# Reordering chunk ends in a two-row delta-rule scan, and a nine-third period in the attention behind it

## The diff under test

In the head scan, row 0's `changes` and `states` of a chunk come before row 1's last weighting, and row 1's come inside the next chunk's first slot. The outputs of both rows come behind the next chunk's first residual products and inputs, and ScalarE copies y in the next chunk's second round, no longer in `settled`. TensorE's `means` follow the residual product of a slot, ahead of its inputs, with the share of that slot and not of the next. The final check's reductions that need no `checked` signal come first. In the second stage, ATT has a distance of 56 thirds, not 54, and PERIOD is 9, not 8.

```diff
--- before.py
+++ after.py
@@ -473,9 +473,11 @@
             nc.scalar.activation(junk[b][:, 1], dw[b], ACT.Square, accum_out=change[:, t:t + 1])
             nc.scalar.activation(junk[b][:, 2], w[b][:, (n * R + REFINE) % 2], ACT.Square, accum_out=size[:, t:t + 1]
                                  ).then_inc(checked[b], 1)
+
+        def keep_y(n, b):
             for other in range(B):
                 act.wait_ge(y_full[other], n + 1)
-            nc.scalar.activation(keep["y"][:, t], py[b], ACT.Copy).then_inc(y_out[b], 1)
+            nc.scalar.activation(keep["y"][:, b * NC + n], py[b], ACT.Copy).then_inc(y_out[b], 1)
 
         for h in range(FROM, 0):
             inputs(h)
@@ -486,6 +488,9 @@
                 for b in range(B):
                     h = 2 * (n * R + r) + b
                     surprise(n, r, b)
+                    if (r, b) == (1, 0) and n:
+                        keep_y(n - 1, 0)
+                        keep_y(n - 1, 1)
                     inputs(h)
                     if r == 0 and n:
                         settled(n - 1, b)
@@ -496,6 +501,8 @@
                     casts(h)
         for b in range(B):
             settled(HC - 1, b)
+        for b in range(B):
+            keep_y(HC - 1, b)
 
     @block.tensor
     def _(pe):
@@ -625,7 +632,7 @@
                     products(u, (i - 26) // 2)
 
         def means(h):
-            for n in share(h + 1, STEPS):
+            for n in share(h, STEPS):
                 q, step = ternary_step(n)
                 if step < 2:
                     mean(q, step)
@@ -668,24 +675,31 @@
             nc.tensor.matmul(py[b], at_chunk(scan, "kqT", t)[:, 2], state[b][:, n % 2], start=False, stop=True).then_inc(y_full[b], 1)
 
         for h in range(FROM, 0):
+            means(h)
             inputs(h)
-            means(h)
         pe.wait_ge(ready, 2)
         for n in range(HC):
             for r in range(R):
                 for b in range(B):
                     h = 2 * (n * R + r) + b
                     residual(n, r, b)
+                    means(h)
                     inputs(h)
                     if late_section(h)[1] == 0:
                         section_row(late_section(h)[0])
                     if late_section(h)[1] == 2:
                         section_columns(late_section(h)[0])
-                    means(h)
-            for b in range(B):
-                states(n, b)
-            for b in range(B):
-                outputs(n, b)
+                    if r == 0 and n:
+                        if b == 0:
+                            states(n - 1, 1)
+                        else:
+                            outputs(n - 1, 0)
+                            outputs(n - 1, 1)
+                if r == R - 1:
+                    states(n, 0)
+        states(HC - 1, 1)
+        for b in range(B):
+            outputs(HC - 1, b)
         pe.wait_ge(ok_ready, 1)
         nc.tensor.transpose(pm[0][0:1, 0:P], okp[:, 3:4], ident[:]).then_inc(ok_t, 1)
 
@@ -949,6 +963,9 @@
                 residual(n, r, 0)
                 inputs(h)
                 late(h)
+                if r == 0 and n:
+                    changes(n - 1, 1)
+                    states(n - 1, 1)
                 residual(n, r, 1)
                 weighted(n, r, 0)
                 inputs(h + 1)
@@ -956,21 +973,24 @@
                 for at in (h, h + 1):
                     if late_section(at)[1] == 3:
                         section(late_section(at)[0])
+                if r == R - 1:
+                    changes(n, 0)
+                    states(n, 0)
                 weighted(n, r, 1)
-            for b in range(B):
-                changes(n, b)
-                states(n, b)
+        changes(HC - 1, 1)
+        states(HC - 1, 1)
+        dve.wait_ge(w_steps, WSTEPS * PAIRS)
+        c.did(nc.vector.tensor_reduce(bmax[:, 2:3], wsmax[:], AX.X, ALU.max))
+        c.did(nc.vector.tensor_reduce(okp[:, 1:2], span[:], AX.X, ALU.max))
+        c.settle()
+        c.did(nc.vector.tensor_scalar(okp[:, 2:3], okp[:, 1:2], SPAN, None, ALU.is_le))
         for b in range(B):
             dve.wait_ge(checked[b], HC)
         c.settle()
         halves = [a[:].rearrange("p (b n) -> p b n", b=B)[:, :, 0:HC] for a in (size, change)]
         c.link(nc.vector.scalar_tensor_tensor(okt.rearrange("p (b n) -> p b n", b=B), halves[0], SETTLED, halves[1],
                                               ALU.mult, ALU.is_ge))
-        c.did(nc.vector.tensor_reduce(okp[:, 0:1], okt, AX.X, ALU.min))
-        dve.wait_ge(w_steps, WSTEPS * PAIRS)
-        c.did(nc.vector.tensor_reduce(bmax[:, 2:3], wsmax[:], AX.X, ALU.max))
-        c.link(nc.vector.tensor_reduce(okp[:, 1:2], span[:], AX.X, ALU.max))
-        c.link(nc.vector.tensor_scalar(okp[:, 2:3], okp[:, 1:2], SPAN, None, ALU.is_le))
+        c.link(nc.vector.tensor_reduce(okp[:, 0:1], okt, AX.X, ALU.min))
         nc.vector.tensor_tensor(okp[:, 3:4], okp[:, 0:1], okp[:, 2:3], ALU.mult).then_inc(ok_ready, 1)
         dve.wait_ge(ok_t, 1)
         c.link(nc.vector.tensor_reduce(okrow[:, 0:1], pm[0][0:1, 0:P], AX.X, ALU.min))
@@ -1190,12 +1210,12 @@
     ADDS = M0 - 2
 
     PREP = (None, 26, 74, 122, 179, 201, 245, 278)
-    ATT = [54 + 54 * i for i in range(NG)]
+    ATT = [54 + 56 * i for i in range(NG)]
     SUMS = [3 * M0 * (i + 1) + 1 for i in range(NG)]
     SPLIT = M0 + 1
     CODES_FROM, CODES_TILES = SPLIT, 22
     BOUND = 3 * (CODES_FROM + CODES_TILES) + 3
-    PERIOD, FIRST = 8, 11
+    PERIOD, FIRST = 9, 11
 
     MIXES = (((0, 0),), ((0, 1),), ((0, 2), (1, 0)), ((0, 3), (1, 1), (2, 0)), ((1, 2), (1, 3), (2, 1)), ((2, 2), (2, 3)))
     mix_no = {m: n for n, m in enumerate(sum(MIXES, ()))}
```

## What the kernel has to compute

```python
# layer 0 attention: per time step
pred = q_t @ H;  err = sum((v_t - pred) ** 2);  surprise = sigmoid(err)
delta = outer(k_t, v_t - k_t @ H)
H = a_t * H + (1 - a_t) * surprise * delta
y_t = q_t @ H
# layer 0 feed-forward: ternary_quant scales each group of 64 weights by the mean of |w|
h = silu(gate) * up;  out = rms_norm(h) @ ternary(w_proj).T
# layer 1 attention: xk, xv, xr mix each position with the one before it
k, v, r = xk @ Wk.T, xv @ Wv.T, sigmoid(xr @ Wr.T)
out = (r * wkv_scan(time_decay, time_first, k, v)) @ Wo.T
# every part: x = x + gate * part(layernorm(x) * (1 + c) + s)
```

## The kernel as it stood

| | |
|---|---|
| time, median of 3 | 1250.74 us (1248.6 to 1251.97) |
| profiled execution | 1256.34 us, span 1254.3 us |
| TensorE matmul busy | 1113.4 us (89%) |
| VectorE busy | 872.1 us (70%) |
| ScalarE busy | 529.6 us (42%) |
| granted TensorE clock, mean | 0.907 |
| granted clock, 106 to 120 us | 0.51 |
| granted clock, 880 to 1030 us | 0.99 |

### One profiled run, no edit

How to read it: one execution, slowest core, us unless ns; L and a number is a source line. 1 busy time by engine, 2 the same in 40 slices (tenths; PEclk the granted TensorE clock), 3 DMA queues, 4 the chain that set the end, 5 groups by cost and what they waited for, 6 DMA issues and landing times. The chain is left out here.

```text
span 1254.3 us, 13092 instructions
## 1 busy us (share of the span) xinstructions
PE 1113.4 (89%) x4385; PEld 554.6 (44%) x4432; DVE 872.1 (70%) x1602; ACT 529.6 (42%) x1102; POOL 169.5 (14%) x143
## 2 busy tenths in 40 slices
PE   7888878669998889998889889999997999989997
PEld 6546643444453444344344344444443444434443
DVE  4786765446675778888579778478795687864554
ACT  3555644235552456345155353255532353521421
POOL 3100000011120312112012130121211000100100
PEclk9756677559998999898899989999999999989999
DMA  8410110403240043223221001113020011100000
GB/s 258 168 51 34 51 34 17 168 8 111 68 118 0 25 143 96 80 63 110 60 72 56 17 26 59 34 45 104 26 67 0 1 59 42 34 34 1 1 34 34
DMA packets 47523, 75.55 MB, mean 60 GB/s; under 512 B 8320, under 2 KB 16000, under 8 KB 47328
## 3 DMA queue, kind: packets, MB, share of 16 engines
q1 hardware_dynamic: 47168, 74.62, 18.8%
q0 software_dynamic: 288, 0.09, 0.2%
HBM read 66.16 MB, written 8.54 MB: 60 GB/s over the span
## 5 line engine op out<-in xcount | busy, mean ns | idle before, releaser
L1462 PE MATMUL g_g<-h,wt 128*128 128x512 f16 x1728 | 399.7, 380 | 7.8 <-DVE hid L1744 2.4
L1462 PEld LDWEIGHTS g_g<-h,wt 128*128 128x128 bf16 (+1 forms) x1728 | 167.6, 98 | 224.5 <-issue 32.2
L1476 PE MATMUL g_d<-wt,parts 128*128 128x512 bf16 (+1 forms) x831 | 202.6, 384 | 10.3 <-DVE tmp L1574 3.5
L1385 PE MATMUL g_o<-shared 128*128 128x512 f32 x384 | 182.6, 619 | 16.2 <-ACT hf L1954 9.3
L2051 ACT ACTIVATE parts<-hid 128x512 f16<-128x512 f32 x108 | 68.0, 629 | 298.2 <-DVE hid L1744 292.8
L1737 DVE SCALAR_TENSOR_TENSOR hid<-th,g_g 128x512 f32<-128x512 f32 x108 | 73.5, 681 | 158.9 <-ACT th L2044 158.9
L1476 PEld LDWEIGHTS g_d<-wt,parts 128*128 128x128 f16 x864 | 83.7, 99 | 119.0 <-issue 20.3
L2161 POOL TENSOR_TENSOR acc<-acc,sqh 128x512 f32<-128x512 f32 x52 | 76.7, 1475 | 328.4 <-ACT sqh L2057 328.4
L1385 PEld LDWEIGHTS g_o<-shared 128*128 128x128 f32 x384 | 75.2, 199 | 100.8 <-issue 73.8
L1749 DVE TENSOR_TENSOR parts<-hid,parts 128x512 f16<-128x512 f32 x108 | 85.9, 795 | 31.8 <-ACT parts L2051 31.6
L1394 PE MATMUL g_o<-shared 128*128 128x512 f32 x128 | 64.2, 649 | 10.2 <-DVE shared L1821 5.2
(11 more groups left out here) (315 smaller groups left out, 1590.5 us busy)
## 6 DMA issues: line engine op xcount, KB each, us to landing
shared<-in_w SPq DMA_DIRECT2D x48, 256.0 KB, 2.7
x<-in_codes SPq DMA_DIRECT2D x32, 264.0 KB, 3.2
w_raw<-in_wt SPq DMA_DIRECT2D x16, 512.0 KB, 3.7
x<-in_wmod SPq DMA_DIRECT2D x7, 1024.0 KB, 5.2
wmod<-in_wmod SPq DMA_DIRECT2D x5, 1024.0 KB, 10.1
codes_f<-x SPq DMA_DIRECT2D x32, 132.0 KB, 1.7
gates<-in_x SPq DMA_DIRECT2D x4, 1024.0 KB, 8.2
x<-in_x SPq DMA_DIRECT2D x4, 1024.0 KB, 5.8
```

Of the source, the lines that this page charges most:

```text
L1385: mm = nc.tensor.matmul(dst[:], w1[:, n % 4, k], xmix[:, w, k], start=(k == 0), stop=(k == KD - 1))
L1462: mm = nc.tensor.matmul(pg[i][:], wide[:, k, o:o + P], h16[f % 2][:, s, k], start=(s == 0 and k == 0), stop=(s == 1 and k == KD - 1))
L1476: mm = nc.tensor.matmul(pd[j][:], parts16[:, t % 3, s, j * P:(j + 1) * P], wd[:, m, :], start=(m == 0 and s == 0), stop=(done and s == 1))
```

## A guess before measuring

The head was taken as bound by a short TensorE-VectorE chain, with TensorE the limit beside the projection. Terms 5 + 1.5 + 2 + 1 = 9.5 us, taken as 8, gave 1243 us, range 1235 to 1250.

## On the chip

Faster: a run takes 2.4% less time than it did.

| | before | after |
|---|---|---|
| time, median | 1249.67 us (4 runs) | 1221.20 us (4 runs, 1214.54 to 1222.45) |
| ratio to before | | 0.9764, 95% interval 0.9735 to 0.9792 |
| profiled execution | 1256.34 us, span 1254.3 us | 1222.45 us, span 1220.3 us |
| TensorE matmul busy | 1113.4 us | 1099.1 us |
| VectorE busy | 872.1 us | 872.3 us |

A forecast was written before the change was run, and what follows sets the result against it.

The forecast's parts named there:

- the chunk boundaries: Head scan: outputs moved behind the next chunk's first products; 1 us at the first boundary, 2 us at each other, 5 us.
- the end of the stage: Head scan's end: copies of y behind the checks cut VectorE's wait by about 2 us, of which 1.5 us gets through.
- the means: Head scan: means asked for behind their slot's residual product no longer stall 11.4 us; a fifth counted, 2 us.
- the 24.9 us: Head scan: VectorE's waiting for residual products, taken as showing room for the gain from the means.
- the 1.5 us taken off for slack: Head scan: states and products interleave on a chain with little slack, so the 9.5 us sum was taken as 8.
- the term for the second stage: Second stage: period nine mends the output projection's 5.2 us wait for the last product; counted 1 us.
- the 9.3 us of waits for `hf` at the first mixes: Second stage: waits at the first mixes, 9.3 us, which the forecast said would stay.
- The way to the slower side: Second stage: later attention blocks collide with second-layer norms and stores, about 12 us of TensorE stalls, 1255 us; slower: 0.06.

## Afterwards

### Why the forecast missed

The main cause of the measured gain is the second attention's new grid in the second stage: its feature blocks follow each other every nine thirds of a tile, not eight, and its groups 56 thirds apart, not 54. It shortened the stretch of the attention blocks from 667.8 to 641.0 us, 26.8 us, while the reordering of the head scan gave 7.2 us. With the head's reordering alone the kernel took 1245.8 us, and with everything 1221.2 us; 1243 us were forecast for everything, with a range of 1235 to 1250.

**The head was sized about right, partly by luck.** The forecast had 8.5 us in three terms for the head (5 us at the chunk boundaries, 1.5 us at the end of the stage, 2 us for the means) and took 1.5 us off the whole because the reordered chain has little slack, which leaves about 7 us. The profile shows 7.2 us and the head alone measured 6.4 us by the medians. VectorE's subtractions show that the step from a chunk's last one to row 0's second round in the next got shorter by 0.8, 3.5 and 1.1 us (expected 1, 2 and 2), and the end of the stage by 1.5 us (expected 1.5). In the profile of the kernel with only the head changed the first of these boundaries gave 3.5 us with the same code, so the single boundaries are not firm.

**The means gave almost nothing.** The forecast counted 2 us for TensorE no longer stalling behind VectorE's scale step. The stall did vanish, 11.4 us to 0.8 us, but VectorE waited 24.9 us before and 25.1 us after for the residual products of later rounds, and the rounds inside the chunks, with 0.3 us in front of the first, gained about 0.2 us in sum. So the 24.9 us, which the forecast read as room, were not room that the means could give back. TensorE's waits for VectorE's weighted rows, in front of its residual and state products, rose from 11.2 to 15.7 us. No run moved the means alone, so this is read from the traces. The 2 us too many here and the 1.5 us taken off for slack cancelled.

**The step that failed was the term for the second stage: 1 us, measured 26.8 us.** It was sized from one line of waits, the 5.2 us for which the output projection waited for the last product of a group. That line did fall, to 2.3 us, but most of the load on VectorE appears elsewhere. One way is this: VectorE's queue delays the tile's product `hid`; ScalarE waits for it, and only behind that, in its program order, empties the side banks; TensorE then waits under the name of ScalarE's bank copy `hf`. So the 9.3 us of waits for `hf` at the first mixes, which the forecast set down as staying, were in part the price of the same crowding. They fell to 4.4 us, and all waits for `hf` in the stretch from 16.5 to 8.6 us. The other way is direct: the waits for banks that VectorE itself empties for its residual additions (`tmp`) fell from 16.3 to 9.7 us, and the forecast did not name them. No single line carries the gain. With period 9 and the old distance the `hf` waits at the first mixes were still 8.1 us, while the stretch was 22.4 us shorter.

One of the two reciprocals of each feature block was left out in two further kernels, sixteen operations of 1.74 us on VectorE and no work of TensorE. With period 8 the kernel got 15.3 us faster by the medians and 12.5 us by the stretch; with period 9 the same cut gave 6.5 and 6.2 us. VectorE's load is thus shown as one cause of the pauses. That the ninth third takes away about half of its effect is what these figures say, but their intervals are as wide as the difference. ScalarE's own attention steps, of which eight stood in front of the bank copy in one pause of 4.26 us, may be another cause; no run here made them fewer.

**A pause costs nearly twice, and the forecast counted it once.** Before, a pause of 4.26 us was followed by eight matmuls in 6.73 us at a granted clock of 0.55, where eight such took 3.60 us at 1.00. Over the attention stretch the same 2352 matmuls were busy for 11.9 us less after the change (618.0 to 606.1 us, the first figure from the kernel with only the head changed), and TensorE was without a matmul for 14.9 us less. So about 12 of the 26.8 us are clock and about 15 are the pauses themselves. No run here held the clock while keeping the pauses, so the split is an account read from the traces, not a test.

**The spare third is not the whole cause.** With the period left at 8 and only the distance raised to 56 the stretch became 10.7 us shorter; with period 9 at distance 54, 22.4 us. With period 9 and every step one third later the kernel took 1234.2 us, 13 us above the change. Nearly all of that loss lay in the first group's block, which was 145.3 us, against 132.8 us with the change and 136.9 us before. One pause there had grown from 1.20 to 7.21 us, and with the slow product behind it that is some 8.5 us. In the other three blocks each of the three kernels with period 9 saved 17 to 23 us. So a period of nine helped in three of four blocks at each of the three placements tried; in the fourth, placement decided. How much a spare third would give with every collision held fixed stays open.

**The way to the slower side did not happen.** Blocks that end four to ten thirds later were feared to collide with the second layer's norms and cost 12 us; the last two blocks, where those norms lie, became 4.9 and 5.4 us shorter.

### What to carry to other kernels

When a dense engine interleaves with side work on a fixed grid, size a change of the grid by the dense engine's idle time plus the clock lost behind it, over the whole stretch, not by the wait that bears the changed step's name. That sum is what there is to gain: here it was some 50 us without a matmul and up to 22 us of clock in the stretch of 668 us, of which the change took 26.8 us. Follow a wait two engines back, since the engine that empties a buffer may itself have been held up by a third. Then try the grid at more than one offset: one third of a tile was worth 13 us here, about half of what the better grid had brought.

### What the runs showed of the hardware

Two executions of the same instruction order can repeat very closely: the profiles of the kernel before and of the one with only the head changed stayed 9.7 to 9.9 us apart at every tile read over 960 us. The ten runs of the second kernel still spread over 11 us. In the attention stretch TensorE ran at the granted clock of 1.00 in 90% of the slices of 4 us before and in 96% after, and the lost clock sat behind single pauses: 0.55 in the 6.8 us after a pause of 4.26 us, 0.60 in the 6.3 us after one of 7.21 us.
